# One state's two products moved ahead of the attention residual, and the second group's first norm moved to the start of the fill

## The chip, the cores and the metric

The kernel runs on one core of a Trainium2 chip. The metric is the device time of one execution, in microseconds (us), as the median of several runs. A core has five engines that run their own instruction queues and meet at semaphores: TensorE (PE in the rows) for matmuls, VectorE (DVE), ScalarE (ACT), GpSimd (POOL) and SyncE (SP), which here only issues DMAs. Each queue runs in program order: an instruction that waits holds up all that stands behind it on its engine.

## What is computed

One decoder layer over 2048 tokens (32 sequences of 64) of width 256, with three residual steps, each behind a layer norm:

```
x = x + ssm(layernorm(x))                # conv, silu, 16 states, each a scan over time
x = x + attention(layernorm(x), ctx)     # 16 heads, keys and values from a 64-wide context
x = x + moe(layernorm(x))                # 8 experts, top 2, and a shared one
```

The first step is what the change touches most. For every state `n` of 16 it computes, per channel and time step,

```
h_n[t] = max(exp(dt * A_n), floor) * h_n[t-1] + max(dt * xc * B_n[t], floor)
y     += C_n[t] * h_n[t]
```

`B_n` and `C_n` are one number per token; the kernel spreads them over the 128 partitions with a matmul each.

## The kernel before

The tokens go through in four groups of 512 (`g` = 0 to 3). Three stages of neighbouring groups run beside each other, and the order on every engine is written out by hand.

**The fill** comes first. It makes group 0's front (first norm, convolution, silu, projections, `dt`), then runs the 16 states of group 0 on VectorE while TensorE folds weights that the attention will need, and slips group 1's front in between the states. The table `FILL_FRONT` says after which state a piece of group 1's front comes; entry 0 is `"ln"`, the first norm of group 1 (`front_ln(1)`), which needs group 1's input (`x_raws[1]`, a 512 KB load) and one power on GpSimd (`rstd(0, 1)`).

**Four bodies** follow, one for each group. Body `g` does the attention of group `g` in eight head pairs, then the attention residual and its norm, the router, and 13 tiles of the experts (`ffn_tile`). Between these it runs the 16 states of group `g + 1` (not in the last body) and the front of group `g + 2` (not in the last two). The table `UNITS` says how many states come at each step. States 0 to 8 come before and within the pairs, state 9 at the first expert tile (`TILE0`), states 10 to 15 at tiles 1, 3, 4, 6, 7 and 8.

**One state on VectorE** is `unit(g, n)`: the product `v = u * B_n` (L1111, reads B from PSUM), then `times_c` of the state before, `h = h * C` (L1102, reads C from PSUM), then the floors of `da` (L1117; for states 9 to 15 ScalarE makes them) and of `v` (L1119), and the scan (L1127). TensorE makes C of state `n - 1` and B of state `n` in `send(g, n)`, two matmuls of 512 columns from line L1378; it waits for the `times_c` before, which frees C's bank, and for the `v` before, which frees B's. ScalarE makes `da` (L706, with L713 and L715 where it floors). GpSimd adds `h * C` to `y` (L552) one state later, and forms each expert tile's product with its gate (L565).

**Around the residual** the queues hold the following. TensorE: after the last pair it multiplies six of eight projection pieces (`project`, L1559), transposes the last pair's weights (`weights_t`, L1537), and goes on with `project` and `context` until the first half of the projection is whole; then norm and router of the residual keep it short of work. VectorE: state 8 in pair 7, then the residual's first half (`x1` + projection, L1333), its norm, the second half, the router (29 short steps, L1223 to L1256), then `ffn_tile(g, 0)` (L1210, L1211) and all of `unit(g + 1, 9)`. TensorE's `send(g + 1, 9)` stands behind `half_up`, the first expert matmuls.

**Loads** all go out on SyncE's one queue. Group 1's input is the last of the first batch, behind the weights to fold and the first expert weights.

Of the kernel before, what the change touches and what calls it, by code (L numbers as in the profile page):

```python
# [33 lines left out]
FRONT = [[], ["conv"], ["silu"], ["split"], ["third_part"], [], [], []]  # L34
C_AT = HP - 1
DOWN_LATE = 3
FILL_FRONT = {0: "ln", 4: "conv_0", 5: "conv_1", 6: "silu", 9: "split", 11: "third_part", 13: "c"}
X3_EARLY = 1
assert len(UNITS) == TILE0 + MT and sum(UNITS) == NS

# [16 lines left out]
def act_floors(g, n):  # L57

    return g > 0 and n >= NS - TILE_N
# [122 lines left out]
def build(nc, a, out):  # L182
# [3 lines left out]
    with ctx:  # L186
# [175 lines left out]
        def _(sp):  # L362
            for name, c in CREDIT["sync"].items():
                sp.sem_inc(s[name], c)
            def load(name, dst, src):
                sp.dma_start(dst, src).then_inc(s[name], 16)
# [83 lines left out]
            load("ld_mix", xp_bc[:, :, :], a["xp_bc"])  # L450
            load("ld_mix", dtw[:, :], a["dtw"])
            load("ld_mix", sel_bc[:, :, :], a["sel_bc"])
            load("ld_const", rope_k[:, :, :], a["rope_k"])
            load("ld_const", rope_q[:, :, :, :], a["rope_q"])
            load("ld_const", sel_comb[:, :, :], a["sel_comb"])
# [4 lines left out]
            load("ld_prep1", wkq_in, a["wkq"])  # L460
            for m in range(RING):
                load_w13(m)
            load_x(1)
            kept = 0
            for n in range(NS):
                while 2 * kept + 2 <= len(heads_at(n)) + (heads_at(n)[0] if heads_at(n) else H):
# [28 lines left out]
        def _(pool):  # L495
# [73 lines left out]
            pool.wait_ge(*s.at("ld_const", 80))  # L569
            turn_keys(0)  # L570
            add_keys(0)
            for n in range(NS):
                unit(0, n)
                if n == 0:
                    rstd(0, 1)
            rstd(1, 0)

            def body(g, ahead, further):
# [387 lines left out]
        def _(dve):  # L966
# [135 lines left out]
                V.tensor_tensor(h[:, n % SLOTS], h[:, n % SLOTS], c, ALU.mult).then_inc(s["hc"], 1)  # L1102

            def unit(g, n):

                steps.start(g * NS + n)
                if n == 0:
                    dve.wait_ge(*s.at("softplus", (g + 1) * SP_N))
                dve.wait_ge(*s.at("pe_b", g * NS + n + 1))
                b = bc_ps[:, :].unsqueeze(1).to_broadcast([P, KD, GT])  # L1110
                steps.mark(V.tensor_tensor(v[:, :, :], u[g % 2][:, :, :], b, ALU.mult))  # L1111
                if n:
                    times_c(g, n - 1)
                if not act_floors(g, n):
                    dve.wait_ge(*s.at("act_da", (g * NS + n + 1) * KD))
                    d3 = da[:, n % 2].rearrange("p k (b t) -> p (k b) t", b=NB)[:, :, 1:]
                    V.tensor_scalar(d3, d3, LOG_FLOOR, None, ALU.max).then_inc(s["da_floor"], 1)  # L1117
                dve.wait_ge(*steps.at(1))
                steps.mark(V.tensor_scalar(v[:, :, :], v[:, :, :], LOG_FLOOR, None, ALU.max))  # L1119
                if act_floors(g, n):  # L1120
                    dve.wait_ge(*s.at("act_da", (g * NS + n + 1) * KD))
                else:
                    dve.wait_ge(*s.at("da_floor", g * NS + n + 1 - floors_on_act(g, n)))
                dve.wait_ge(*steps.at(2))
                if n >= SLOTS:
                    dve.wait_ge(*s.at("y_add", y_base(g) + n - SLOTS + 1))
                steps.link(V.tensor_tensor_scan(h[:, n % SLOTS].rearrange("p k t -> p (k t)"),  # L1127
                                                da[:, n % 2].rearrange("p k t -> p (k t)"),
                                                v[:, :, :].rearrange("p k t -> p (k t)"),
                                                0.0, ALU.mult, ALU.add))  # L1130
# [133 lines left out]
            dve.wait_ge(*s.at("mem_set", 9))  # L1264
            front_conv(0)
            front_silu(0)
            front_w(0)
            for part_ in range(3):
                front_series(0, part_)
# [33 lines left out]
            def body(g, ahead, further):  # L1303
# [11 lines left out]
                for p in range(HP):  # L1315
# [8 lines left out]
                    for n in states(PAIR0 + p, ahead):  # L1324
                        unit(g + 1, n)
                dve.wait_ge(*s.at("out_done", g * 16))
                for j in range(2):
                    if j:
                        if further:
                            front_series(g + 2, 0)  # L1330
                        x3_lo(g, 0)
                    dve.wait_ge(*s.at("pe_wo", 2 * g + j + 1))
                    V.tensor_tensor(x2[:, 2 * j:2 * j + 2, :], x1[:, 2 * j:2 * j + 2, :],  # L1333
                                    q_ps[j][:, :].rearrange("p (t d) -> p t d", t=2),
                                    ALU.add).then_inc(s["x2_ready"], 1)
                    dve.wait_ge(*s.at("x2_ready", g * 4 + j + 1))
                    layernorm(2, g, x2, j)
# [11 lines left out]
                for m in range(MT):  # L1349
                    if m:  # L1350
                        ffn_tile(g, m)
                    for n in states(TILE0 + m, ahead):
                        unit(g + 1, n)
                    if ahead and m == TAIL_C:
                        times_c(g + 1, NS - 1)
                    if further and m == TAIL_C:
                        front_dt(g + 2)
                    if further and m == TAIL_C + 1:
                        front_out(g + 2)
                    if ahead and m == TAIL_LN:  # L1360
                        tail_ln(g + 1)
# [8 lines left out]
        def _(pe):  # L1370
# [380 lines left out]
            def body(g, ahead, further):  # L1751
# [39 lines left out]
                for n in states(PAIR0 + HP - 1, ahead)[1:]:  # L1791
                    send(g + 1, n)
                weights_t(g, HP - 1)
                project(g, 0, 1)
                context(g, HP // 2 - 1, 0)
                project(g, 1, 1)
# [16 lines left out]
                for m, w in first:  # L1813
                    half_up(g, m, w, 1)
                for m in range(MT):
                    now = states(TILE0 + m, ahead)
                    if m >= 2:
                        ffn_up(g, m, 0, further)
                    if m == 1:
# [109 lines left out]
```

## Time and profile before

| | |
|---|---|
| median of 3 runs | 1012.19 us |
| the runs | 1008.7 to 1012.51 us |
| profiled execution, its own time | 1011.23 us |
| its span, first to last instruction | 1009.2 us |
| TensorE, VectorE busy | 851.4 us (84%), 762.6 us (76%) |
| ScalarE, GpSimd busy | 469.7 us (47%), 313.6 us (31%) |

The 2.03 us between the profiled time and its span lie before the first and after the last instruction. The fill ends near 176 us of the span; the bodies follow it. The busy shares are means over stages that are bound by different engines, so the rows are read stage by stage, by what ended each engine's idle time.

### The profile page before, as it was taken

The numbers are of one execution on the slowest core, as the hardware profiler recorded it, in microseconds if no ns is written. First come the engines' busy times: TensorE is split into PE (matmuls) and PEld (weight loads), VectorE is DVE, ScalarE is ACT, GpSimd is POOL, SyncE is SP. The second block draws the span as 40 slices with busy tenths as digits, with TensorE's granted clock in tenths as the row PEclk, the third lists the DMA queues.
The fourth block names the chain that finished last, engine by engine and source line by source line (L and its number), as shares of the span: only waits on it lengthen the run. The fifth ranks groups of instructions, "written<-read, shape, count | busy, mean of one in ns | idle before, by whom it ended". The sixth has DMA issues, their size and how long they took to land. (4 is left out here: it accounts for less than half of the span.)

```text
span 1009.2 us, 12016 instructions
## 1 busy us (share of the span) xinstructions
PE 851.4 (84%) x4156; PEld 587.9 (58%) x4156; DVE 762.6 (76%) x1005; ACT 469.7 (47%) x1177; POOL 313.6 (31%) x195
## 2 busy tenths in 40 slices
PE   0368887699997779899987879999977798999898
PEld 0154356355575558465675657665755584667786
DVE  4699998988979997888979997799578844342532
ACT  3565684355645454356725524444354422443221
POOL 4023331123221672133313661233216720000132
PEclk9669975899998899999997999999988999999899
DMA  9035951111102323311103324211032233110341
GB/s 306 5 125 219 338 213 32 64 63 43 52 1 75 98 84 136 94 64 53 43 1 100 104 72 130 92 70 57 1 99 76 82 115 113 66 45 19 100 146 52
DMA packets 43996, 92.00 MB, mean 91 GB/s; under 512 B 8032, under 2 KB 19552, under 8 KB 43328
## 3 DMA queue, kind: packets, MB, share of 16 engines
q1 hardware_dynamic: 43936, 91.23, 26.7%
q8 instruction: 33, 0.54, 0.2%
q14 instruction: 27, 0.22, 0.1%
HBM read 76.02 MB, written 15.20 MB: 90 GB/s over the span
## 5 line engine op out<-in xcount | busy, mean ns | idle before, releaser
L1378 PE MATMUL bank<-x_hi,w_hl 128*128 128x512 f32 x752 | 268.8, 420 | 22.5 <-DVE region L1210 11.8
L552 POOL TENSOR_TENSOR y<-y,h 128x1024 f32<-128x1024 f32 x62 | 152.5, 2460 | 188.2 <-DVE h L1127 187.6
L1378 PEld LDWEIGHTS bank<-x_hi,w_hl 128*128 128x128 f32 x752 | 145.7, 194 | 63.8 <-issue 33.4
L1127 DVE TENSOR_TENSOR_SCAN h<-da,v 128x1024 f32<-128x1024 f32 x64 | 155.3, 2427 | 5.9
L1378 PE MATMUL bank<-x_lo,w_hl 128*128 128x512 f32 x376 | 150.9, 401 | 0.0
L617 ACT ACTIVATE region<-bank 128x512 f32<-128x512 f32 x116 | 69.1, 597 | 171.6 <-PE bank L1510 113.4
L565 POOL TENSOR_TENSOR region<-region 128x512 f32<-128x512 f32 x52 | 84.8, 1632 | 177.3 <-ACT region L617 143.2
L1183 DVE TENSOR_TENSOR region<-bank,rope_q 128x1024 f32<-128x1024 f32 x96 | 115.3, 1220 | 26.0 <-PE bank L1378 23.5
L1510 PE MATMUL bank<-region,n_mat 128*64 128x512 f32 x512 | 122.7, 623 | 11.7 <-ACT region L749 8.3
L749 ACT ACTIVATE region<-bank,sm_s 128x64 f32<-128x64 f32 x256 | 76.2, 323 | 58.7 <-DVE sm_s L1195 58.7
L1636 PE MATMUL bank<-w,region 128*128 128x256 f32 x416 | 100.9, 390 | 0.0
L559 POOL TENSOR_TENSOR region<-region,sm_s 128x512 f32<-128x512 f32 x32 | 36.9, 1153 | 183.4 <-DVE sm_s L1201 183.4
L766 ACT ACTIVATE region<-bank 128x512 f32<-128x512 f32 x52 | 31.0, 597 | 130.1 <-PE bank L1378 117.4
L1636 PEld LDWEIGHTS bank<-w,region 128*128 128x128 f32 x416 | 82.8, 199 | 14.3 <-issue 0.8
L706 ACT ACTIVATE da<-dt,a_neg 128x504 f32<-128x504 f32 x128 | 84.4, 716 | 2.1 <-DVE dt L1091 2.1
L1510 PEld LDWEIGHTS bank<-region,n_mat 128*64 128x64 f32 x512 | 36.2, 142 | 80.3 <-issue 62.9
L1378 PEld LDWEIGHTS bank<-x_lo,w_hl 128*128 128x128 f32 x376 | 73.1, 194 | 14.0
L1378 PE MATMUL bank<-bc_parts,sel_bc 96*128 96x512 bf16 x128 | 44.2, 424 | 41.0 <-DVE h L1102 25.1
L1111 DVE TENSOR_TENSOR v<-u,bank 128x1024 f32<-128x1024 f32 x64 | 77.0, 1204 | 1.9 <-PE bank L1378 1.5
L1102 DVE TENSOR_TENSOR h<-h,bank 128x1024 f32<-128x1024 f32 x64 | 77.6, 1212 | 0.0
L1210 DVE SCALAR_TENSOR_TENSOR region<-region,bank 128x512 f32<-128x512 f32 x52 | 35.6, 685 | 49.5 <-ACT region L766 48.7
L1559 PE MATMUL bank<-u_mat,region 128*128 128x256 f32 x256 | 58.6, 379 | 0.0
(185 smaller groups left out, 1258.1 us busy)
## 6 DMA issues: line engine op xcount, KB each, us to landing
w_hl<-w_split SPq DMA_DIRECT2D x52, 512.0 KB, 3.9
w_hl<-w_split SPq DMA_DIRECT2D x32, 768.0 KB, 4.3
w<-in_w SPq DMA_DIRECT2D x52, 128.0 KB, 2.2
w_split<-w_hl SPq DMA_DIRECT2D x8, 768.0 KB, 3.3
x<-in_w SPq DMA_DIRECT2D x13, 256.0 KB, 9.3
x_raw<-in_x SPq DMA_DIRECT2D x4, 512.0 KB, 5.0
region<-in_wq SPq DMA_DIRECT2D x1, 2048.0 KB, 9.6
w_split<-x_hi SPq DMA_DIRECT2D x4, 512.0 KB, 6.0
```

Of the source, the lines that this page charges most:

```text
L552: nc.gpsimd.tensor_tensor(y[:, :, :], y[:, :, :], h[:, n % SLOTS], ALU.add).then_inc(s["y_add"], 1)
L565: nc.gpsimd.tensor_tensor(act_h[:, m, :], th_f[:, m % 2, :], gw[:, m % 2, :], ALU.mult).then_inc(s["pool_act"], 1)
L617: nc.scalar.activation(dst, src, ACT.Copy).then_inc(s[name], 1)
L706: nc.scalar.activation(dst, src, ACT.Exp, scale=a_neg[:, k, n:n + 1]).then_inc(s["act_exp" if act_floors(g, n) else "act_da"], 1)
L749: nc.scalar.activation(ex[:, b, :], r2[:, b * SEQ:(b + 1) * SEQ], ACT.Exp, bias=sm_s[:, 0, b:b + 1], accum_out=sm_s[:, 1, b:b + 1]).then_i ...
L1102: V.tensor_tensor(h[:, n % SLOTS], h[:, n % SLOTS], c, ALU.mult).then_inc(s["hc"], 1)
L1111: steps.mark(V.tensor_tensor(v[:, :, :], u[g % 2][:, :, :], b, ALU.mult))
L1127: steps.link(V.tensor_tensor_scan(h[:, n % SLOTS].rearrange("p k t -> p (k t)"), da[:, n % 2].rearrange("p k t -> p (k t)"), v[:, :, :].re ...
L1183: V.tensor_tensor(prod[:, t, :, :].rearrange("p c (b s) -> p c b s", b=NB), src.to_broadcast([P, 2, NB, SEQ]), tab.to_broadcast([P, 2, NB, ...
L1378: last = mm(b, l, r, start=i_ == 0, stop=i_ == len(pairs) - 1)
L1510: last = mm(r2[hd * DC:(hd + 1) * DC, :], n_mat[:, p, c, blk, :], prod[:, tile, c, :], start=i_ == 0, stop=i_ == len(todo) - 1)
L1636: last = mm(w2_ps[t // 2][:, (t % 2) * D:(t % 2 + 1) * D], act_h[:, m, t * P:(t + 1) * P], w2[:, slot, :], start=m == 0 and t % 2 == 0, st ...
```

## The change

It has two parts; no instruction is added or taken away.

**First part.** `front_ln(1)` leaves its place after state 0 of the fill and goes on VectorE between `front_silu(0)` and `front_w(0)`. GpSimd's `rstd(0, 1)` goes ahead of state 0; on that queue nothing stands between the two places. The load of group 1's input goes ahead of the constants (rope tables, gate weights, context), just behind `sel_bc`.

**Second part.** `unit` is cut into `unit_open` (the product `v` and the `times_c` of the state before) and `unit_close` (floors and scan). For state 9 of bodies 0 to 2 the open part goes ahead of the residual's first half, the close part stays behind `ffn_tile(g, 0)`. TensorE's `send(g + 1, 9)` goes from behind `half_up` to just behind `weights_t` of the last pair.

```
-FILL_FRONT = {0: "ln", 4: "conv_0", 5: "conv_1", 6: "silu", 9: "split", 11: "third_part", 13: "c"}
+FILL_FRONT = {4: "conv_0", 5: "conv_1", 6: "silu", 9: "split", 11: "third_part", 13: "c"}
...
             load("ld_mix", sel_bc[:, :, :], a["sel_bc"])
+            load_x(1)
             load("ld_const", rope_k[:, :, :], a["rope_k"])
...
             for m in range(RING):
                 load_w13(m)
-            load_x(1)
...
             add_keys(0)
+            rstd(0, 1)
             for n in range(NS):
                 unit(0, n)
-                if n == 0:
-                    rstd(0, 1)
...
             def unit(g, n):
+                unit_open(g, n)
+                unit_close(g, n)
+
+            def unit_open(g, n):
...
                 if n:
                     times_c(g, n - 1)
+
+            def unit_close(g, n):
+
                 if not act_floors(g, n):
...
             front_silu(0)
+            front_ln(1)
             front_w(0)
...
                 dve.wait_ge(*s.at("out_done", g * 16))
+                for n in states(TILE0, ahead):
+                    unit_open(g + 1, n)
                 for j in range(2):
...
                     for n in states(TILE0 + m, ahead):
-                        unit(g + 1, n)
+                        if m:
+                            unit_open(g + 1, n)
+                        unit_close(g + 1, n)
...
                 weights_t(g, HP - 1)
+                for n in states(TILE0, ahead):
+                    send(g + 1, n)
                 project(g, 0, 1)
...
                 for m in range(MT):
-                    now = states(TILE0 + m, ahead)
+                    now = states(TILE0 + m, ahead and m > 0)
```

VectorE's queue in the fill, before: state 0 (`v`, floors, scan), the norm of group 1 (`x_raw` into `ln_stats`, `ln_mv`, `ln_s`), the first product of state 1.

```order
L1111 TENSOR_TENSOR v<-u,bank 128x1024
L1117 TENSOR_SCALAR da<-da 128x16x63
L1119 TENSOR_SCALAR v<-v 128x1024
L1127 SCALAR_TENSOR_TENSOR h<-da,v 128x1024
L982 BN_STATS ln_stats<-x_raw 128x6 x4
L985 MEMSET ln_s 128x4
L987 BN_AGGR ln_mv<-ln_stats 128x2 x4
```

After, the same norm stands behind the silu (`xc`), and the first step of `front_w` (`v<-fa`) behind it:

```order
L1025 SCALAR_TENSOR_TENSOR xc<-fb,u 128x1024
L981 BN_STATS ln_stats<-x_raw 128x6 x4
L984 MEMSET ln_s 128x4
L986 BN_AGGR ln_mv<-ln_stats 128x2 x4
L988 TENSOR_SCALAR ln_s<-ln_mv 128x4
L991 TENSOR_TENSOR ln_s<-ln_s 128x4
L992 TENSOR_TENSOR ln_s<-ln_s 128x4
L993 TENSOR_SCALAR ln_s<-ln_s 128x4
L994 TENSOR_TENSOR ln_s<-ln_s 128x4
L995 SCALAR_TENSOR_TENSOR ln_s<-ln_mv,ln_s 128x4
L1051 TENSOR_SCALAR v<-fa 128x1024
```

All 15 instructions of the norm have moved ahead of state 0; state 1's product now follows state 0's scan at once.

VectorE's queue behind the router in a body, before: the first tile (`region`), state 9 whole, the second tile.

```order
L1210 SCALAR_TENSOR_TENSOR region<-region,bank 128x512
L1211 TENSOR_TENSOR region<-region,bank 128x512
L1111 TENSOR_TENSOR v<-u,bank 128x1024
L1102 TENSOR_TENSOR h<-h,bank 128x1024
L1119 TENSOR_SCALAR v<-v 128x1024
L1127 SCALAR_TENSOR_TENSOR h<-da,v 128x1024
```

After, `v` and `h` stand between state 8's scan and the residual (`x<-x,bank`):

```order
L1133 SCALAR_TENSOR_TENSOR h<-da,v 128x1024
L1114 TENSOR_TENSOR v<-u,bank 128x1024
L1101 TENSOR_TENSOR h<-h,bank 128x1024
L1342 TENSOR_TENSOR x<-x,bank 128x512
L981 BN_STATS ln_stats<-x 128x6 x2
```

Two products have left the queue behind the router and stand ahead of the residual.

TensorE's queue after the last pair, before, from the first six projection pieces (`u_mat`) on; `ident,region` is `weights_t`, `at_t,bd` is `context`:

```order
L1559 MATMUL bank<-u_mat,region 128x256 x12
L1537 MATMUL bank<-ident,region 128x128 x4
L1559 MATMUL bank<-u_mat,region 128x256 x2
L1548 MATMUL bank<-at_t,bd 128x128 x4
L1559 MATMUL bank<-u_mat,region 128x256 x2
```

After:

```order
L1570 MATMUL bank<-u_mat,region 128x256 x12
L1548 MATMUL bank<-ident,region 128x128 x4
L1389 MATMUL bank<-bc_parts,sel_bc 128x512 x2
L1570 MATMUL bank<-u_mat,region 128x256 x2
L1559 MATMUL bank<-at_t,bd 128x128 x4
```

The two matmuls of `send` now stand in the middle of the projection that the residual waits for.

## Rows read from the trace of the kernel before

**Rows 1.** The page, part 1: busy us (share) and instructions of each engine

```profile
PE 851.4 (84%) x4156; PEld 587.9 (58%) x4156; DVE 762.6 (76%) x1005; ACT 469.7 (47%) x1177; POOL 313.6 (31%) x195
```

**Rows 2.** Timeline of VectorE (DVE), fill: start, duration, engine line operation, [idle before <-releaser]

```profile
10.42 0.17 DVE L1261 TENSOR_SCALAR conv_w<-conv_w 128x8 f32<-128x8 f32 x1 [1.34 <-DMA sel_bc<-in_sel_bc]
...
33.81 0.69 DVE L1052 TENSOR_SCALAR v<-fa 128x1024 f32<-128x1024 f32 x1 [9.20 <-ACT fa L665]
...
53.29 1.40 DVE L982 BATCH_NORM_STATS2 ln_stats<-x_raw 128x6 f32<-128x256 f32 x4
...
57.38 1.21 DVE L1111 TENSOR_TENSOR v<-u,bank 128x1024 f32<-128x1024 f32 x1
...
122.53 1.22 DVE L1111 TENSOR_TENSOR v<-u,bank 128x1024 f32<-128x1024 f32 x1
```

**Rows 3.** Timeline of TensorE (PE), fill: the products' matmuls

```profile
53.27 1.08 PE L1378 MATMUL bank<-bc_parts,sel_bc 96*128 96x512 bf16 x2
...
121.42 0.60 PE L1378 MATMUL bank<-bc_parts,sel_bc 96*128 96x512 bf16 x2
```

**Rows 4.** Timeline of GpSimd (POOL), fill: last work on the keys

```profile
17.61 3.26 POOL L536 TENSOR_TENSOR bd<-kr,region 64x512 f32<-64x512 f32 x2
```

**Rows 5.** Timeline of ScalarE (ACT), fill: first convolution input

```profile
12.54 0.78 ACT L631 ACTIVATE u<-bank,vecs,conv_w 128x512 f32<-128x512 f32 x1 [1.36 <-PE bank L1405]
```

**Rows 6.** Timeline of VectorE, first body: around the first residual

```profile
285.66 1.21 DVE L1102 TENSOR_TENSOR h<-h,bank 128x1024 f32<-128x1024 f32 x1
...
288.16 2.29 DVE L1127 TENSOR_TENSOR_SCAN h<-da,v 128x1024 f32<-128x1024 f32 x1
...
292.93 0.69 DVE L1333 TENSOR_TENSOR x<-x,bank 128x512 f32<-128x512 f32 x1 [2.48 <-PE bank L1559]
```

**Rows 7.** Timeline of TensorE, first body: from the projection to the tail

```profile
281.16 0.60 PE L1378 MATMUL bank<-bc_parts,sel_bc 96*128 96x512 bf16 x2
...
281.59 5.34 PE L1559 MATMUL bank<-u_mat,region 128*128 128x256 f32 x24
...
286.77 0.60 PE L1537 MATMUL bank<-ident,region 128*128 128x128 f32 x4
...
315.09 0.64 PE L1823 MATMUL bank<-ident,comb 128*96 128x128 f32 x4 [1.24 <-DVE comb L1256]
...
318.67 1.03 PE L1378 MATMUL bank<-bc_parts,sel_bc 96*128 96x512 bf16 x2 [1.87 <-DVE h L1102]
...
330.52 0.47 PE L1378 MATMUL bank<-x_hi,w_hl 128*128 128x512 f32 x1 [3.39 <-DVE region L1211]
...
378.36 1.97 PE L1464 MATMUL bank<-ident,y 128*128 128x128 f32 x8 [4.26 <-POOL y L552]
```

**Rows 8.** Timeline of VectorE, first body: after the router, first tiles

```profile
316.27 1.21 DVE L1111 TENSOR_TENSOR v<-u,bank 128x1024 f32<-128x1024 f32 x1
...
318.53 0.87 DVE L1119 TENSOR_SCALAR v<-v 128x1024 f32<-128x1024 f32 x1
...
325.40 1.15 DVE L1119 TENSOR_SCALAR v<-v 128x1024 f32<-128x1024 f32 x1
...
335.00 4.27 DVE L1127 TENSOR_TENSOR_SCAN h<-da,v 128x1024 f32<-128x1024 f32 x1
```

**Rows 9.** Timeline of GpSimd, first body: tile products (L565)

```profile
317.58 1.27 POOL L565 TENSOR_TENSOR region<-region 128x512 f32<-128x512 f32 x1 [15.08 <-ACT region L617]
...
324.71 1.29 POOL L565 TENSOR_TENSOR region<-region 128x512 f32<-128x512 f32 x1 [0.45 <-ACT region L617]
...
337.08 3.25 POOL L565 TENSOR_TENSOR region<-region 128x512 f32<-128x512 f32 x1
```

**Rows 10.** Lines of VectorE, whole run: count, min/median/max ns, first and last start

```profile
L1102 DVE TENSOR_TENSOR h<-h,bank x64: 1206/1212/1215, 58.5 to 801.3; 128x1024 f32<-128x1024 f32 x64
L1111 DVE TENSOR_TENSOR v<-u,bank x64: 1166/1212/1222, 48.1 to 794.6; 128x1024 f32<-128x1024 f32 x64
L1119 DVE TENSOR_SCALAR v<-v x64: 677/684/2040, 50.2 to 796.8; 128x1024 f32<-128x1024 f32 x64
```

More of the change, by code:

```diff
@@ L36 @@
 DOWN_LATE = 3
-FILL_FRONT = {0: "ln", 4: "conv_0", 5: "conv_1", 6: "silu", 9: "split", 11: "third_part", 13: "c"}
+FILL_FRONT = {4: "conv_0", 5: "conv_1", 6: "silu", 9: "split", 11: "third_part", 13: "c"}
 X3_EARLY = 1
@@ L452, in _ @@
             load("ld_mix", sel_bc[:, :, :], a["sel_bc"])
+            load_x(1)
             load("ld_const", rope_k[:, :, :], a["rope_k"])
@@ L462, in _ @@
                 load_w13(m)
-            load_x(1)
             kept = 0
@@ L571, in _ @@
             add_keys(0)
+            rstd(0, 1)
             for n in range(NS):
                 unit(0, n)
-                if n == 0:
-                    rstd(0, 1)
             rstd(1, 0)
@@ L1104, in unit, with unit_open @@
             def unit(g, n):
+                unit_open(g, n)
+                unit_close(g, n)
+            def unit_open(g, n):
                 steps.start(g * NS + n)
@@ L1113, in unit, with unit_close @@
                     times_c(g, n - 1)
+            def unit_close(g, n):
                 if not act_floors(g, n):
@@ L1266, in _ @@
             front_silu(0)
+            front_ln(1)
             front_w(0)
@@ L1326, in body @@
                 dve.wait_ge(*s.at("out_done", g * 16))
+                for n in states(TILE0, ahead):
+                    unit_open(g + 1, n)
                 for j in range(2):
@@ L1352, in body @@
                     for n in states(TILE0 + m, ahead):
-                        unit(g + 1, n)
+                        if m:
+                            unit_open(g + 1, n)
+                        unit_close(g + 1, n)
                     if ahead and m == TAIL_C:
@@ L1793, in body @@
                 weights_t(g, HP - 1)
+                for n in states(TILE0, ahead):
+                    send(g + 1, n)
                 project(g, 0, 1)
@@ L1815, in body @@
                 for m in range(MT):
-                    now = states(TILE0 + m, ahead)
+                    now = states(TILE0 + m, ahead and m > 0)
                     if m >= 2:
```

## The prediction

> **What bounds the kernel now.** The busy shares come first: TensorE 84%, VectorE 76%, nothing full [rows 1]. So no engine bounds the whole, and the question is which engine the others wait for at the places that the change touches. For that I read the timelines of VectorE and TensorE with what ended each idle time, first of the fill, then of the first body.
>
> In the fill VectorE sets the pace. It waits 9.20 us for ScalarE ahead of `front_w` [rows 2], while TensorE makes the front's projections, and from state 0 on it is nearly always busy. The norm of group 1 lies in that busy stretch: it starts at 53.29, and the next state's `v` starts at 57.38 [rows 2], so it holds the states up by 4.09 us.
>
> In a body there are two regimes. Ahead of the residual TensorE sets the pace: VectorE ends state 8's scan at 288.16 + 2.29 = 290.45 and then idles 2.48 us until the projection is whole [rows 6]. Behind the router it is VectorE: TensorE waits 1.24 us for the router's last step, 1.87 us for state 9's `times_c`, 3.39 us for an expert tile, and 4.26 us at the tail for GpSimd's additions to `y`, which follow the last scans [rows 7]. The reader should see that each of these waits ends with a VectorE instruction or with one that hangs on it, so time taken out of VectorE's queue just behind the router goes through to the end of the body. Bodies 0, 1 and 2 show the same pattern; the rows are of the first.
>
> **Part 1, the norm in the fill.** It costs VectorE 4.09 us where it stands. In its new place it has the 9.20 us wait to itself, so its cost there is nothing, and 5.1 us of cover are left. If its input or its power came late, the first 5.1 us of that would be free too and the rest would count in full. Input: the 512 KB load is now issued before the constants. Power: it stands behind GpSimd's work on the keys, which ends at 17.61 + 3.26 = 20.87 [rows 4]; the wait of VectorE begins at 33.81 - 9.20 = 24.61, so GpSimd has 3.7 us to spare.
>
> The earlier load is issued behind `sel_bc`, so it can delay that only by sharing the engines. VectorE waits for `sel_bc` until 10.42 [rows 2], and what it then makes is first used at 12.54, by an instruction of ScalarE that TensorE releases [rows 5]. So up to about 1.9 us of delay would be hidden; the constants behind it on SyncE's queue have longer still. I take 0.
>
> What is late next: state 1's `v` needs its B, and TensorE's two matmuls for it start at 53.27 and end at 54.35 [rows 3]. Today that is hidden by the norm. So `v` starts at 54.35 and not at 53.29, and the gain is 57.38 - 54.35 = **3.03 us**. Bounds: 4.09 if TensorE were there sooner. The lower bound comes from the end of the fill. TensorE's B of state 11 ends at 121.42 + 0.60 = 122.02 [rows 3] and VectorE uses it at 122.53 [rows 2]: a lead of 0.51 us. If TensorE's weight folding there did not move forward with VectorE, only 0.51 us would be left. I take 3.03, because that stretch follows from loads and stores that earlier states release, so it should move as a whole.
>
> **Part 2, the products of state 9.** Removed behind the router: the two products, 318.53 - 316.27 = 2.26 us on VectorE [rows 8], in each of three bodies. Added ahead of the residual: the same 2.26 us in an idle time of 2.48 us [rows 6], so they fit with 0.2 us over, and more with the delay that follows.
>
> `send` ahead of the residual: two matmuls of the same shape take 0.43 us until the next one starts (281.16 to 281.59) [rows 7]. They stand in an unbroken run of TensorE that ends in the residual, so the residual, its norm and the router come 0.43 us later, and nothing hides that. What they leave behind `half_up` is worth nothing, since TensorE waits there for the router anyway [rows 7]. Bounds: 0 if TensorE's run had slack, 0.60, the whole duration, if nothing overlapped.
>
> The added wait: `send` waits for the `times_c` of state 8's unit, which ends at 285.66 + 1.21 = 286.87 [rows 6]. TensorE gets there after four transposes that start at 286.77 and take 0.60, to 287.37 [rows 7], so `times_c` is done by then, with 0.5 us over. Behind it on TensorE stand the rest of the projection and the context, and the residual waits for them.
>
> Next the two floors that follow. GpSimd's first tile product starts at 317.58 [rows 9] and state 9's floor at 318.53 takes 0.87 us [rows 8], against 0.68 alone [rows 10]. Moved up to about 316.7, it runs before GpSimd starts: 0.19 us gained. But the scan then lies over that first tile product. What happens when they meet is seen later: a scan of 4.27 us from 335.00 to 339.27 [rows 8] (others take 2.29 [rows 6]), and a tile product from 337.08 that takes 3.25 us, to 340.33 [rows 9], although 1.27 is its usual time. So it ends 1.06 us after the scan. GpSimd would then run its first product near 319.8 and not at 318, its addition to `y` and its second product follow, and that second product would lie on state 10's floor. Today that floor takes 1.15 us [rows 8], having met the product at 324.71 to 326.00 [rows 9]; the line's range is 0.68 to 2.04 [rows 10]. I take the middle between 1.15 and 2.04, so 0.45 us are lost; bounds 0.47 gained and 0.89 lost.
>
> The Trainium skill ("SBUF — State Buffer", section "SBUF: two separate sides") states that GpSimd and VectorE share one pair of ports as an exclusive lock, held for the whole instruction by whichever starts first, against VectorE operations in a two-port mode or with two SBUF inputs. The rows of scan and product agree with it. It speaks against this change in one place: taken to its end it gives the full 0.89 us loss on every second floor, and the sum below would be 1.3 us smaller. The moved products themselves read PSUM as second input and would be outside it.
>
> For the last, the rows tell the same: in all 64 cases `v` takes 1.17 to 1.22 us and `times_c` 1.21 [rows 10], with GpSimd busy or not. So GpSimd's addition, released by state 8's scan, does not stretch them in their new place.
>
> Sum of a body: 2.26 - 0.43 + 0.19 - 0.45 = 1.57 us. Best: 2.26 + 0.19 + 0.47 = 2.92. Worst: 2.26 - 0.60 + 0.19 - 0.89 = 0.96. Three bodies: **4.7 us**, between 2.9 and 8.8.
>
> **The sum.** 3.03 + 4.7 = 7.7 us. The profiled execution took 1011.23 us, so 1003.5. The median of the three runs is 0.96 higher, and by it the sum is 1004.5. I say **1004.0**. With all bounds: at best 4.09 + 8.8 = 12.9 us gained (998.3), at worst 0.51 + 2.9 = 3.4 (1007.8).
>
> **The rivals.**
>
> *The bodies give nothing.* The residual is later by 0.43 us, and some other chain behind the router ends last: GpSimd's products and additions, or ScalarE's `da` for states 10 and 11. For it: GpSimd's first products are pushed back, as above. Against: TensorE's waits of 3.39 us and 1.87 us are for VectorE [rows 7], and its 3.39 us alone covers more than the whole gain of a body. Time: 1011.23 - 3.03 = 1008.2.
>
> *The fill gives little*, because TensorE's folding runs at its own pace with 0.51 us of lead. For it: that lead is small. Against: what it folds is released by earlier steps of the same chain. Time: 1011.23 - 0.51 - 4.7 = 1006.0.
>
> *Everything fits better* than I take: B comes earlier, floors meet nothing. Time near 1000, up to 998.3.
>
> *Slower.* TensorE stands at `send` with the projection behind it, since `times_c` is not done, and VectorE cannot go on because the residual lacks the projection. Each us of that wait beyond the 0.5 us of lead delays the residual by one us in each of three bodies. It eats the whole gain from 7.7 / 3 = 2.6 us a body on; at 4.5 us a body it would give 1011.23 - 7.7 + 13.5 = 1017.0. For it: the lead is only 0.5 us. Against: both sides of that lead hang on the same pair, and the change puts nothing ahead of either.
>
> *The change doesn't do what it says*: the norm still waits in its new place past 33.81, since its load or GpSimd's keys are late. It needs more than 5.1 us of delay, or 3.7 us on GpSimd; I count this with the fill that gives little.
>
> **How the numbers follow.** Forecast 0.58; bodies nothing 0.15; fill little 0.12; all fits better 0.10; slower 0.05. About 0.5% (5.1 us) is what a measurement of this kernel can tell from no change. The forecast's gain of 7.7 is over that, its lower end is not: 0.52 of its 0.58 go to faster. All that fits better goes there, and of the small fill (5.2 us gained) half: 0.52 + 0.10 + 0.06, some 0.69. Same: 0.06 + 0.15 + 0.06, so 0.26. Slower 0.05. The range takes in the bounds nearly whole and the case where the bodies give nothing: 999.5 to 1008.9.
>
> **What would show it.** In the changed trace: the norm between 24.6 and 29, with an idle time left ahead of `front_w`; state 1's `v` near 54.4 with a wait of about 1 us for TensorE; the fill's end 3 us earlier. In each body: `v` and `times_c` of state 9 between state 8's scan and the residual, with 0.5 to 0.7 us of idle time left; the residual 0.43 us later against the last pair; no wait of TensorE for `times_c` behind the router; the second expert tile nearly 2 us earlier against the residual. The prediction is wrong if VectorE's floors and scans grow by more than 1 us a body, if TensorE waits at `send` ahead of the projection, or if the lead of B in the late fill turns into waits of VectorE.

## The result, and the profile of the changed kernel

| | before | changed |
|---|---|---|
| median of 10 runs | 1012.35 us | 1002.01 us |
| the runs | 1008.70 to 1014.68 us | 999.30 to 1007.55 us |
| profiled execution, its span | 1011.23, 1009.2 us | 1001.89, 1000.1 us |

The ratio is 0.9901, with a 95% interval from 0.9879 to 0.9923: a gain of 10.0 us, between 7.8 and 12.2. (A ratio, here and below, is the estimate that goes with its interval; it is not exactly the quotient of the two medians shown.) The forecast was 1004.0, a gain of 7.7 us on the profiled execution. The direction held and the time lies within the range; the gain is 2.3 us above the sum, by its interval 0.1 to 4.5.

The two spans differ by 9.1 us. Of these, 4.80 are won by the end of the fill (state 15's scan starts at 155.17 before and at 150.37 in the changed kernel), 2.53 in the three stretches of the bodies that the second part reaches (from state 8's scan to the tail), and 1.77 in stretches that the change does not touch.

The busy times say little, as [rows 1] did before. The page's first part of the changed kernel:

```profile
PE 849.0 (85%) x4156; PEld 588.4 (59%) x4156; DVE 762.4 (76%) x1005; ACT 469.1 (47%) x1177; POOL 315.9 (32%) x195
```

VectorE did the same 762 us of work; within the shorter span it stood still for 9 us less.

**The beginning of the fill.** Timeline of VectorE, changed kernel, columns as in [rows 2]:

```profile
12.18 0.17 DVE L1267 TENSOR_SCALAR conv_w<-conv_w 128x8 f32<-128x8 f32 x1 [3.25 <-DMA sel_bc<-in_sel_bc]
...
13.95 4.31 DVE L1013 SCALAR_TENSOR_TENSOR u<-conv_in,conv_w,u 128x512 f32<-128x512 f32 x6 [1.52 <-ACT conv_in L616]
19.44 1.34 DVE L1025 SCALAR_TENSOR_TENSOR xc<-fb,u 128x1024 f32<-128x1024 f32 x1 [1.18 <-ACT fb L637]
20.71 1.39 DVE L981 BATCH_NORM_STATS2 ln_stats<-x_raw 128x6 f32<-128x256 f32 x4
...
25.72 0.16 DVE L991 TENSOR_TENSOR ln_s<-ln_s 128x4 f32<-128x4 f32 x1 [2.44 <-POOL ln_s L516]
...
30.14 0.69 DVE L1051 TENSOR_SCALAR v<-fa 128x1024 f32<-128x1024 f32 x1 [3.47 <-ACT fa L664]
...
50.78 1.22 DVE L1114 TENSOR_TENSOR v<-u,bank 128x1024 f32<-128x1024 f32 x1 [1.20 <-PE bank L1389]
```

The norm lies where it should, ahead of `front_w`, from 20.71 on, and 3.47 us of the wait are left. State 1's `v` waits 1.20 us for TensorE, as the sum had it. But `front_w` itself starts 3.67 us earlier than in [rows 2] (30.14 against 33.81), and nothing in the prediction says so. The row that explains it had stood in the trace of before, on VectorE and GpSimd:

```profile
14.03 8.17 DVE L1014 SCALAR_TENSOR_TENSOR u<-conv_in,conv_w,u 128x512 f32<-128x512 f32 x6 [3.38 <-ACT conv_in L617]
...
14.01 1.85 POOL L527 TENSOR_TENSOR region<-kr,rope_k 128x256 f32<-128x256 f32 x2 [5.92 <-DMA kr<-in_ctx]
```

The six steps of the convolution took 8.17 us there, and 4.31 us in the changed kernel. Before, GpSimd's work on the keys began at 14.01 and lay over them until 20.87 [rows 4]; they ended at 22.20. Now the context, which stands behind group 1's input on SyncE's queue, lands later, and the keys begin when the convolution is over, at 18.26 (GpSimd, changed kernel):

```profile
18.30 1.41 POOL L527 TENSOR_TENSOR region<-kr,rope_k 128x256 f32<-128x256 f32 x2 [10.35 <-DMA kr<-in_ctx]
19.78 2.13 POOL L531 TENSOR_TENSOR kr<-kr,rope_k 128x512 f32<-128x512 f32 x1
21.99 2.60 POOL L536 TENSOR_TENSOR bd<-kr,region 64x512 f32<-64x512 f32 x2
```

**The late fill** gave something back. State 10's scan is 6.59 us earlier than before, state 11's only 4.81. The two scans, before and in the changed kernel:

```profile
120.20 2.29 DVE L1127 TENSOR_TENSOR_SCAN h<-da,v 128x1024 f32<-128x1024 f32 x1
...
126.17 2.29 DVE L1127 TENSOR_TENSOR_SCAN h<-da,v 128x1024 f32<-128x1024 f32 x1
```

```profile
113.61 2.29 DVE L1133 TENSOR_TENSOR_SCAN h<-da,v 128x1024 f32<-128x1024 f32 x1
...
121.36 2.29 DVE L1133 TENSOR_TENSOR_SCAN h<-da,v 128x1024 f32<-128x1024 f32 x1
```

TensorE's rows there in the changed kernel, and VectorE's `v` of state 11:

```profile
109.01 1.13 PE L1692 MATMUL bank<-x,ident 128*128 128x512 f32 x2 [1.65 <-DMA x<-in_w]
111.77 2.08 PE L1692 MATMUL bank<-x,ident 128*128 128x512 f32 x2 [1.63 <-DMA x<-in_w]
113.64 1.91 PE L1698 MATMUL bank<-x_lo,minus_id 128*128 128x512 f32 x2
115.34 1.83 PE L1698 MATMUL bank<-at_t,minus_id 128*128 128x512 f32 x2
117.01 0.60 PE L1389 MATMUL bank<-bc_parts,sel_bc 96*128 96x512 bf16 x2
...
117.72 1.22 DVE L1114 TENSOR_TENSOR v<-u,bank 128x1024 f32<-128x1024 f32 x1 [1.81 <-PE bank L1389]
```

TensorE waits twice for expert weights. Pairs of matmuls of one shape, 1.13 us at 109.01, then take 1.83 to 2.08 us, and the product B of state 11 stands behind three of them. The granted clock fell there. The view by stretches gives the length, the busy time and count of instructions of TensorE, its weight loads, VectorE, ScalarE and GpSimd, then the granted clock (1.00 is 2.4 GHz, 0.50 is 1.2 GHz), the DMA engines' share and GB/s:

```profile
111.00:117.00 6.00, 5.23 (x6) 2.00 (x7) 4.82 (x5) 1.23 (x2) 1.79 (x2) 0.50 1.03 319
```

The clock stood at 1.00 from 105 to 109, where TensorE was busy for 2.36 of 4 us, and at 0.78 from 109 to 111. The lead of 0.51 us that the prediction saw in [rows 2, 3] has become a wait of 1.81 us.

**The first body**, VectorE, answering [rows 6, 8], and the two matmuls of `send` on TensorE, answering [rows 7]:

```profile
284.72 1.22 DVE L1114 TENSOR_TENSOR v<-u,bank 128x1024 f32<-128x1024 f32 x1
285.86 1.21 DVE L1101 TENSOR_TENSOR h<-h,bank 128x1024 f32<-128x1024 f32 x1
287.41 0.69 DVE L1342 TENSOR_TENSOR x<-x,bank 128x512 f32<-128x512 f32 x1 [0.34 <-PE bank L1570]
...
311.60 0.69 DVE L1125 TENSOR_SCALAR v<-v 128x1024 f32<-128x1024 f32 x1
...
318.28 1.64 DVE L1125 TENSOR_SCALAR v<-v 128x1024 f32<-128x1024 f32 x1
...
281.45 0.60 PE L1389 MATMUL bank<-bc_parts,sel_bc 96*128 96x512 bf16 x2
```

The two products fill VectorE's wait and leave 0.34 us of it. TensorE stands nowhere at `send`. State 9's floor takes 0.69 us (0.87 in [rows 8]) and state 10's 1.64 (1.15). GpSimd's first tile product now meets state 9's scan (312.37 to 314.66) and takes 2.85 us, not 1.27 [rows 9], and the next one starts just ahead of that floor:

```profile
312.91 2.85 POOL L565 TENSOR_TENSOR region<-region 128x512 f32<-128x512 f32 x1 [15.92 <-ACT region L616]
...
318.08 1.29 POOL L565 TENSOR_TENSOR region<-region 128x512 f32<-128x512 f32 x1
```

### The profile page after: what moved, and what is told of

Same layout as the page of the kernel before. It is cut to its first block and busy times, and to the rows that moved or that the text cites. A ratio compares the mean times of both kernels' runs of the same rounds, so it can differ in the third digit from the quotient of the medians.

```text
span 1000.1 us, 12016 instructions
## 1 busy us (share of the span) xinstructions
PE 849.0 (85%) x4156; PEld 588.4 (59%) x4156; DVE 762.4 (76%) x1005; ACT 469.1 (47%) x1177; POOL 315.9 (32%) x195
## 5 line engine op out<-in xcount | busy, mean ns | idle before, releaser
L565 POOL TENSOR_TENSOR region<-region 128x512 f32<-128x512 f32 x52 | 87.7, 1687 | 176.9 <-ACT region L616 142.3
```

Of the source, the lines that this page charges most:

```text
L565: nc.gpsimd.tensor_tensor(act_h[:, m, :], th_f[:, m % 2, :], gw[:, m % 2, :], ALU.mult).then_inc(s["pool_act"], 1)
```

## The experiments

Single runs of one kernel on one chip spread by up to 12.6 us, so the medians are read with their intervals, and a mechanism is read from the rows.

### Each part alone

`e1_norm_only` is the kernel before with the first part of the diff, `e2_products_only` the kernel before with the second part.

> The first part alone (norm, its load and its power moved; state 9 of the bodies as before). Theory A (the fill gained three things: 3.67 us because GpSimd's work on the keys no longer runs over the convolution, 2.92 us from the hidden norm, minus 1.78 us given back in the late fill): the fill ends 4.8 us earlier, and the bodies change by less than 1 us each; time about 1007 (1006 to 1008.5). Theory B (only the norm counts, as the prediction had it; the rest of the fill's gain came from elsewhere): the fill ends 3.0 us earlier, time about 1009.3.

> The second part alone (products and their matmuls ahead of the residual; the fill as before). The prediction's sum says 1.57 us a body, 4.7 us in three: 1007.6. My reading of the changed trace says that each body wins about 1.6 us up to the second tile, and that body 1 gives it back in later meetings of VectorE and GpSimd: 2.5 to 4 us in all, 1008.3 to 1009.8. Rival (the bodies give nothing): 1012. The fill must end within 0.2 us of the kernel before.

Measured against 1012.95 us of before: the first part 1005.69, ratio 0.9938 (0.9915 to 0.9962), a gain of 6.3 us; the second part 1009.30, ratio 0.9964 (0.9940 to 0.9989), a gain of 3.6 us. They add up to the whole. Both gain, so the rival that the bodies give nothing is out. Theory B of the first part (1009.3, the norm alone) lies at the upper end of its interval (0.9915 to 0.9962 of 1012.95 is 1004.3 to 1009.1) and outside it: the first part brings more than the hidden norm. Three finer expectations missed. The time of `e1_norm_only` is 0.3 us below its range; in its trace the fill ends 5.93 us earlier and not 4.8, and two of the bodies' stretches differ by more than the 1 us expected (1.32 longer, 1.06 shorter). In the trace of `e2_products_only` the fill ends 2.21 us later than before, where 0.2 us were allowed: ahead of state 5 VectorE waits 2.76 us for TensorE (not at all before), at group 1's convolution, which the second part does not touch.

### What freed the convolution

`e3_load_only` moves nothing but the load; the norm stays behind state 0:

```
             load("ld_mix", sel_bc[:, :, :], a["sel_bc"])
+            load_x(1)
...
                 load_w13(m)
-            load_x(1)
```

> Kernel before with nothing but the load of group 1's input moved up behind sel_bc; the norm stays behind state 0. Theory A (context lands later, so GpSimd's keys start near 18 us and the six convolution steps run alone): six steps 4.3 us instead of 8.2, the first step of front_w 3.7 us earlier, fill's end 2 to 3.7 us earlier, time 1008.5 to 1010.5. Theory B (the order of the loads means nothing, the front gained by the norm's new place): six steps still 8.2 us, front_w within 0.3 us, time 1012.

`e4_keys_late` moves no load and no norm, and makes GpSimd wait for the convolution:

```
             pool.wait_ge(*s.at("ld_const", 80))
+            pool.wait_ge(*s.at("conv", CONV_N))
             turn_keys(0)
             add_keys(0)
```

> Kernel before with one wait added on GpSimd: the work on the keys starts only when the six convolution steps are done. No load and no norm moved. Theory A (sharing between GpSimd and VectorE stretched the convolution): six steps 4.3 us, front_w 3.7 us earlier, time as with the load alone, 1008.5 to 1010.5. Rival C (the convolution was slow because of the loads in flight, or because its inputs came later): six steps stay near 8 us, front_w within 0.5 us.

VectorE and GpSimd in `e4_keys_late`:

```profile
14.50 4.31 DVE L1015 SCALAR_TENSOR_TENSOR u<-conv_in,conv_w,u 128x512 f32<-128x512 f32 x6 [1.52 <-ACT conv_in L618]
...
30.79 0.69 DVE L1053 TENSOR_SCALAR v<-fa 128x1024 f32<-128x1024 f32 x1 [9.35 <-ACT fa L666]
...
18.95 1.40 POOL L527 TENSOR_TENSOR region<-kr,rope_k 128x256 f32<-128x256 f32 x2 [10.97 <-DVE u L1015]
```

VectorE in `e3_load_only`:

```profile
14.10 4.31 DVE L1014 SCALAR_TENSOR_TENSOR u<-conv_in,conv_w,u 128x512 f32<-128x512 f32 x6 [1.52 <-ACT conv_in L617]
...
30.07 0.69 DVE L1052 TENSOR_SCALAR v<-fa 128x1024 f32<-128x1024 f32 x1 [9.24 <-ACT fa L665]
```

With the keys held back and nothing else changed in the program, the six steps take 4.31 us and `front_w` starts 3.02 us earlier than in [rows 2]; with the load alone it is 4.31 us and 3.74 us earlier. Rival C falls. As times the two give 1011.64 and 1011.75, ratios 0.9976 (0.9947 to 1.0005) and 0.9985 (0.9957 to 1.0012): 1.5 to 2.4 us in the middle, not told apart from nothing, nor from the 3.7 us between the two profiles. Both times lie outside the 1008.5 to 1010.5 that theory A gave. In the traces the lead did not last either: at state 15's scan 1.96 us are left of it in `e3_load_only` (state 11 gives back 1.75 there too), and in `e4_keys_late` that scan is 0.57 us later than before, chiefly by a wait of 2.64 us for TensorE ahead of state 5.

`e9_context_first` asks the opposite: the changed kernel, with the context issued ahead of group 1's input again.

```
             load("ld_mix", sel_bc[:, :, :], a["sel_bc"])
-            load_x(1)
...
             load_ctx(0)
+            load_x(1)
             load("ld_prep1", wq_in, a["wq"])
```

> The changed kernel, but the constants and the context are issued ahead of group 1's input, as in the kernel before (the input still comes ahead of the weights, and the norm stays in its new place). Theory A (the six convolution steps take as long as GpSimd's keys lie over them, and the keys start when the context lands): keys start before 17 us, six steps take more than 4.6 us, up to 8.2 if the keys start near 14; the norm stays hidden. Time between the changed kernel's and 3.7 us more: 1002 to 1005.7. Rival (the new order of loads is not what freed the convolution): keys start near 18 and six steps take 4.3 us also with the old order.

Its rows on VectorE and GpSimd, and then the same of `e2_products_only`, which has before's order of loads:

```profile
13.95 8.08 DVE L1013 SCALAR_TENSOR_TENSOR u<-conv_in,conv_w,u 128x512 f32<-128x512 f32 x6 [2.82 <-ACT conv_in L616]
...
14.63 1.85 POOL L527 TENSOR_TENSOR region<-kr,rope_k 128x256 f32<-128x256 f32 x2 [6.62 <-DMA kr<-in_ctx]
```

```profile
14.56 5.13 DVE L1014 SCALAR_TENSOR_TENSOR u<-conv_in,conv_w,u 128x512 f32<-128x512 f32 x6 [1.53 <-ACT conv_in L617]
...
16.86 2.27 POOL L527 TENSOR_TENSOR region<-kr,rope_k 128x256 f32<-128x256 f32 x2 [8.84 <-DMA kr<-in_ctx]
```

The collision is back, and the convolution takes 8.08 us. All profiled executions of this study, by the start of GpSimd's keys (the convolution starts between 13.85 and 14.56 in all):

| keys start, us | six steps, us | kernels |
|---|---|---|
| 14.01, 14.63 | 8.17, 8.08 | before, `e9_context_first` |
| 15.50 | 6.13 | `e10_prep_late` |
| 16.60 to 16.86 | 4.65 to 5.13 | `e12_send_floor`, `e1_norm_only`, `e2_products_only` |
| 17.28, 17.42 | 4.66, 4.84 | `e6_floor_early`, `e8_changed_again` |
| 18.25 and later | 4.31 or 4.32 | changed, `e3`, `e4`, `e5`, `e7`, `e11` |

So the theory holds: it is the overlap that stretches the steps. The table also offers a reason why the medians of `e3_load_only` and `e4_keys_late` gained less than the profiles: with one order of loads the context lands earlier in one execution and later in another (14.01 and 16.86 in before's order, 15.50 to 18.68 in the changed one). The profile of before had caught the collision nearly whole; its median run need not have. `e9_context_first` measured 1002.97 in four runs, ratio 0.9900 (0.9854 to 0.9945). It can't be told from the changed kernel, so how much of the 10 us the order of the loads is worth in the median stays open, between nothing and about 3.7 us.

The Trainium skill ("SBUF — State Buffer", section "SBUF: two separate sides") states an exclusive lock on ports that VectorE and GpSimd share, against VectorE operations with two SBUF inputs among others. The convolution's steps have two (`conv_in` and `u`), and the table agrees with it.

### The late fill

`e5_send_between` puts the products for states 11 and 12 between the halves of the weights' split in the changed kernel:

```
+EARLY_SEND = (9, 10)
...
                 for m in w13_at(n):
                     w13_whole(m)
+                if n in EARLY_SEND:
+                    send(0, n + 2)
                 for m in w13_at(n):
                     w13_rest(m)
```

> The changed kernel, and in the late fill TensorE's products for states 11 and 12 stand between the two halves of the expert weights' split and not behind both. Theory A (the 1.78 us given back there is VectorE waiting for B of state 11, which stands behind weights that load late): no wait of VectorE for B at state 11, the scans of states 11 to 15 keep the 6.6 us that state 10 has on the kernel before, the fill ends up to 1.8 us earlier than in the changed kernel, time up to 1.8 us below it. Theory B (the weights themselves bound the late fill): state 11 comes earlier, but the wait turns up at a later state or at the fill's end, and the fill ends as in the changed kernel.

TensorE and VectorE:

```profile
113.58 1.06 PE L1390 MATMUL bank<-bc_parts,sel_bc 96*128 96x512 bf16 x2
...
116.04 1.22 DVE L1115 TENSOR_TENSOR v<-u,bank 128x1024 f32<-128x1024 f32 x1
...
119.50 0.69 DVE L1124 TENSOR_SCALAR da<-da 128x1008 f32<-128x1008 f32 x1 [1.11 <-ACT da L706]
```

B of state 11 is there in time, and VectorE waits 1.11 us for ScalarE's `da` instead: `da` stands in ScalarE's queue behind copies of the same split, for which ScalarE waited 4.06 us on TensorE (granted clock 0.50 again from 111 to 117). State 11 still loses 1.19 us against state 10. That is theory B. The median is 997.83 us, ratio 0.9864 (0.9828 to 0.9900), 4 us below the changed kernel, which neither theory gives; the two intervals overlap. In its trace most of the difference lies in the bodies (table below), which this edit does not touch. `e10_prep_late` therefore moves the loads that compete with those weights:

```
-PREP2_AT = 6
+PREP2_AT = 8
```

> The changed kernel with the last fold's weights (1.5, 1 and 2 MB) issued two states later, behind expert weights that they now stand ahead of. Theory A (what is given back in the late fill is the expert weights' landing, since the transfer engines are full there): TensorE's waits of 1.65 and 1.63 us for these weights fall below 0.5 us, no wait for B at state 11, and the fill ends up to 1.8 us earlier, 1000 to 1002. Rival (everything in that stretch is needed, so the wait moves): a wait of TensorE for the fold's weights of 1 us or more appears behind state 12, and VectorE waits at a later state; fill's end no earlier.

TensorE and VectorE:

```profile
131.09 2.88 PE L1712 MATMUL bank<-region 64*128 64x64 f32 x16 [10.19 <-DMA region<-in_wo]
...
137.99 1.22 DVE L1114 TENSOR_TENSOR v<-u,bank 128x1024 f32<-128x1024 f32 x1 [7.95 <-PE bank L1389]
```

The waits for the expert weights ahead of state 11 are gone and state 11 loses nothing, so the loss starts with them. But TensorE then waits 10.19 us for the fold's weights and VectorE 7.95 us behind it: 1010.46 us, ratio 0.9966 (0.9940 to 0.9992). The rival expectation holds, with a wait far above the 1 us that it named: the stretch needs all its bytes, and moving one load puts off another. `e8_changed_again` repeats the changed kernel unaltered:

> The changed kernel once more, unaltered, beside the three others on their chip. 1002 (999 to 1005). If the convolution's six steps hang on when the context lands, they may take other times than 4.31 us here, and so may the late fill's wait for B of state 11 (1.20 us or nothing).

1002.05, ratio 0.9897 (0.9870 to 0.9923), the same as the first time. In its trace state 11 loses nothing, as in that of `e1_norm_only` (states 10 and 11 both 5.65 and both 5.94 us earlier than before). TensorE there, and the view by stretches:

```profile
110.19 1.12 PE L1692 MATMUL bank<-x,ident 128*128 128x512 f32 x2 [1.58 <-DMA x<-in_w]
111.15 1.02 PE L1698 MATMUL bank<-x_lo,minus_id 128*128 128x512 f32 x2
...
113.32 0.60 PE L1389 MATMUL bank<-bc_parts,sel_bc 96*128 96x512 bf16 x2 [0.29 <-DVE h L1101]
```

```profile
111.00:117.00 6.00, 3.76 (x9) 0.98 (x7) 5.88 (x7) 4.28 (x7) 1.81 (x2) 1.00 1.07 393
```

TensorE waits 1.58 us for the same weights, but the clock stays at 1.00. From the first matmul behind that wait to the product it takes 3.13 us (110.19 to 113.32), where the changed kernel's first execution took 5.24 (111.77 to 117.01). At that pace the product would have started at 114.90 there and ended at 115.50, an estimate from these rows, and VectorE was free for it at 115.91 (117.72 less its wait of 1.81). So by this estimate the late weights alone would have cost nothing at state 11; with the fallen clock they did. The 1.78 us is not a fixed price of the change: `e6_floor_early`, whose fill is the same, loses 1.16 us at state 11, at a clock of 0.50 from 111 to 117.

### The body, and a faster version

`e6_floor_early` moves state 9's floor ahead as well, into a wait in the middle of the residual. Its core (the floor also leaves its old place):

```
                     layernorm(2, g, x2, j)
+                    for n in states(TILE0, ahead and j == 0):
+                        unit_floor(g + 1, n)
```

> The changed kernel, and the floor of state 9's v (0.68 us) goes from behind the first expert tile into VectorE's wait between the two halves of the residual (1.36 us idle there in bodies 0 and 1, 2.50 in body 2). Theory A (behind the router the time is VectorE's own): scan of state 9 0.68 us earlier against the router's end in each body, 0 to 2 us in all, time 1000 to 1002. Rival (what is won behind the router is lost in meetings with GpSimd): the next floors grow by as much, time as the changed kernel.

VectorE, first body:

```profile
291.36 0.68 DVE L1130 TENSOR_SCALAR v<-v 128x1024 f32<-128x1024 f32 x1
...
293.95 0.69 DVE L1184 TENSOR_TENSOR x_lo<-bank,x_hi 128x512 fp32r<-128x512 f32 x1 [0.77 <-ACT x_hi L616]
...
317.65 0.68 DVE L1130 TENSOR_SCALAR v<-v 128x1024 f32<-128x1024 f32 x1
```

The floor is hidden, with 0.77 us of the wait left, and state 10's floor takes 0.68 us, not 1.64. The time is 998.00 us, ratio 0.9868 (0.9835 to 0.9901), below the 1000 to 1002 that theory A gave. `e12_send_floor` joins this with the edit of `e5_send_between`, `e7_all` adds to both that GpSimd takes the norm's power ahead of the keys, and `e11_floor_prep` joins the floor with the late loads.

> Both edits above, and GpSimd's power for the norm goes ahead of its work on the keys, so that this work can't begin before the convolution is over, however early the context lands. Theory A: convolution steps 4.3 us, norm done about 2 us earlier in its slot, no change in front_w; with the two edits 1.8 to 3.8 us below the changed kernel, 998.5 to 1000.5. Rival: keys now meet later VectorE steps and the front loses what it won: front_w later than 30.7.

> State 9's floor in the wait between the halves of the residual, and the fold's weights issued two states later. If both theories hold: 998 (996 to 1000). If the later weights only move a wait: 999.5 to 1001.

> State 9's floor in the wait between the halves of the residual, and the products for states 11 and 12 between the halves of the weights' split. In its own run each gave about 4 us by the median of six runs, of which the traces explain 0.6 to 2. If the medians were right and add up: 994. If the traces are right: 998 to 1000.

Measured: `e7_all` 999.86, ratio 0.9873 (0.9842 to 0.9904); `e12_send_floor` 1000.34, ratio 0.9862 (0.9828 to 0.9896); `e11_floor_prep` 1009.11, ratio 0.9949 (0.9924 to 0.9974), above both of its expectations, spoiled by the late loads as `e10_prep_late` was. The medians of `e5` and `e6` do not add up. The four versions without late loads lie 2 to 4 us below the changed kernel and can't be told from each other; each interval overlaps the changed kernel's. In `e7_all` the keys began at 23.73 and the convolution took 4.31 us, as wanted, but `front_w` came 1.38 us later than in the changed kernel: four matmuls of the front took 3.78 us there and 1.98 in the changed kernel (rows below).

What a body costs can be read more finely from the traces than from the times: from the start of state 8's scan to the first sum of the tail (`x1`; 288.16 to 381.88 in body 0 of before, 282.40 to 375.33 of the changed kernel), summed over the three bodies. The two ends of the first, in the changed kernel:

```profile
282.40 2.29 DVE L1133 TENSOR_TENSOR_SCAN h<-da,v 128x1024 f32<-128x1024 f32 x1
...
375.33 1.27 DVE L1157 TENSOR_TENSOR x<-x_raw,bank 128x512 f32<-128x512 f32 x2
```

The sums:

| | sum of three bodies, us | mean |
|---|---|---|
| second part absent: before, `e1`, `e3`, `e4` | 279.58, 280.59, 280.65, 280.93 | 280.44 |
| second part: changed, `e2`, `e5`, `e8`, `e9`, `e10` | 277.05, 276.02, 273.37, 276.32, 273.85, 275.71 | 275.39 |
| second part and early floor: `e6`, `e7`, `e11`, `e12` | 272.01, 271.41, 272.99, 272.03 | 272.11 |

No value of one line reaches into another. The second part is worth 5.05 us, the early floor 3.28 us more (2 at most were expected; the shorter floor of state 10 was not counted). Values within one line differ by up to 3.7 us, so these means are rough. The clock alone does not make the lines: before, the changed kernel and `e11_floor_prep`, all at a mean granted clock of 0.922 or 0.923, read 279.58, 277.05 and 272.99. The profiled pair alone shows 2.53 us (279.58 and 277.05), since before happened to be the shortest of its line and the changed kernel the longest of its own.

## Why the prediction was right, and where it was wrong

- **The norm.** 3.03 us predicted; 2.92 measured (state 1 is 6.59 us earlier, `front_w` 3.67). TensorE's B is what comes late next, as said. The norm lies from 20.71 on and not from 24.6, since the convolution ends earlier.
- **The earlier load** is the step that failed. It was taken as 0, on the ground that `sel_bc` could be late by 1.9 us unseen. That part held, barely: VectorE waits until 12.18 and not 10.42 [rows 2], and ScalarE's first convolution input starts at 12.46, as in [rows 5] (12.54). But the load was followed only to those who wait for it, and not to what stands behind it on the same queue. The context behind it came later, and GpSimd's keys with it, which had been lying over the convolution. I had used the keys' last row [rows 4] as cover for the power, and named the shared ports as a danger behind the router, without asking what the same keys did to VectorE at 14 us. In the two profiles `front_w` is 3.67 us earlier by it.
- **The power's spare time** of 3.7 us shrank, for the same reason: the norm waited 2.44 us for it and was still hidden.
- **The lead of 0.51 us** in the late fill was named as the lower bound, and a wait of VectorE there as a sign that the prediction is wrong. That sign came in the profiled run, where 1.78 us were lost, and in `e6_floor_early` (1.16); in two others with the same fill nothing was lost. The forecast took the stretch to move as a whole. It did not: B of state 11 came 4.41 us earlier and VectorE's states 6.59. The prediction had no place for the clock.
- **The products** cost and fit as costed: 2.26 us moved, unstretched, 0.34, 0.34 and 0.66 us of idle time left ahead of the three residuals (0.5 to 0.7 predicted).
- **`send` ahead of the residual** was priced at 0.43 us; the residual is 0.24 us later against state 8's scan, in every body and in every kernel that has it. About 0.09 us of the difference is TensorE's next block of `context` (0.89 us, not 0.98); the rest the rows don't show. The 0.5 us of lead at `send` held: no wait. So the rival that ends slower never came up, and the 1.87 us that TensorE waited for `times_c` behind the router [rows 7] are gone.
- **The floors.** 0.18 us gained on state 9's (0.19 predicted). State 10's takes 1.64, 1.61 and 1.63 us in the three bodies; 1.60 was predicted, the middle between 1.15 and 2.04. But 1.15 was one body's value: in the twelve bodies without the second part that floor takes 0.68 to 1.33 us, 0.98 in the mean, so the loss is nearer 0.65 than 0.45.
- **The bodies' sum** was 4.7 us; the traces give 5.05 over ten profiles, the profiled pair alone 2.53, and the second part alone 3.6 us by its time (1.1 to 6.1). The second expert tile comes 1.60 us earlier against the residual; nearly 2 were forecast.
- **The chances** add up to 0.68 for faster and 0.27 for the same, not 0.69 and 0.26.

So the norm and, over all the profiles, the bodies stand with their mechanism and size. That the total of the profiled pair came out near the sum is partly luck: the unforeseen 3.67 us at the front, the 1.78 given back later, the bodies' 2.53 in place of 4.7 and the 1.77 us from untouched stretches partly cancel. In that pair the fill brought 4.80 us against 3.03. How much of the median's gain is the freed convolution is not settled: the times of `e3`, `e4` and `e9` are too wide for it.

## What to carry to other kernels

Follow a moved DMA not only to those who wait for it, but to every load behind it on its queue and to the work that those loads release; that work may stretch, as here, the steps of an engine that waits for none of it. An operation that takes longer than its shape takes elsewhere in the same trace (here 8.17 us for six steps of 128x512; the same operation on that shape takes 0.69 us in L1210) is a cost to be read off before any change. And where executions differ by several us, sum the same stretch over several profiles of kernels that share its code: it told 5 us from 3 us where the medians could not.

## What the runs showed of the hardware

**Landing times vary with one order of issue.** VectorE's wait for `sel_bc` ended at 10.42 in before and at 12.79 in `e2_products_only`, with the same queue ahead of it, and the keys started at 14.01 and 16.86.

**TensorE's pace at the start.** The same four matmuls in the changed kernel and in `e7_all`:

```profile
25.43 1.98 PE L1389 MATMUL bank<-fb,dtw 128*128 128x512 f32 x4 [0.69 <-ACT fb L616]
```

```profile
25.31 3.78 PE L1401 MATMUL bank<-fb,dtw 128*128 128x512 f32 x4 [0.69 <-ACT fb L617]
```

In both, four matmuls of 3.75 us and a wait of 0.69 us stand ahead of them, and the profile gives a granted clock of 1.00 (2.4 GHz) for the stretch. In `e2_products_only`, `e9_context_first` and `e12_send_floor` the four take 3.69 to 3.78 us too, and there, as in `e7_all`, the front takes about 1.5 us longer from the end of `xc` to the start of `front_w` (10.8 to 10.9 us, against 9.2 to 9.4 in the other ten profiles). What made the pace differ is not in these rows.

**The spread between runs goes with the clock.** Of 35 runs of the kernel before on one chip, the 12 with the lowest mean granted clock (0.914) have a median of 1016.2 us, the 12 with the highest (0.927) 1010.2 us: 6 us with nothing changed in the program. Whether the clock is the cause is not shown by this.
